# Six instead of four of 36 sampling taps by hat products, and the transformer stages spread anew over the tiles

### What is the reference?

```python
# 4 images of 32x32 pixels (1024 tokens), 64 channels; G=4 groups of HC=16, K2=9 taps: 36 taps per pixel
def deform_sample(img, offset, mask, dilation, pad):     # bilinear read of each tap at a learned position
    py = row + base_y + off[:, :, 0];  px = column + base_x + off[:, :, 1]
    y0, x0 = floor(py), floor(px);     wy, wx = py - y0, px - x0
    return (gather(y0, x0) * (1 - wy) * (1 - wx) + gather(y0, x0 + 1) * (1 - wy) * wx
            + gather(y0 + 1, x0) * wy * (1 - wx) + gather(y0 + 1, x0 + 1) * wy * wx) * mask
...
attn = softmax(einsum('bgnc,bgckn->bgnk', qf, ks_))      # over the 9 taps of a group
out = einsum('bgnk,bgckn->bgnc', attn, vs_)
x = x + out @ w_proj + b_proj
t = t + attention(layer_norm(t))                         # 4 heads over 1024 tokens
t = t + top2_of_8_experts(layer_norm(t))
```

### What was edited?

Tap 7 of groups 0 and 1 joins tap 8 of all four groups, so that images 1 to 3 fetch 30 taps a tile and have six products each (18 in all in place of 12). An entry of a tile is then loaded by two DMAs. The order of x and y spreads, shares and mixes on TensorE and of the hats on ScalarE is changed, so that the next product's parts come between those of the present one. The lists of the turns place products and sampling tiles differently.

```diff
-WHOLE = tuple(g * K2 + K2 - 1 for g in range(G))
+WHOLE_SETS = ((K2 - 1, G), (K2 - 2, 2))
+WHOLE = tuple(g * K2 + k for k, groups in WHOLE_SETS for g in range(groups))
...
@@ ScalarE
-            def hats(n):
+            def hats(n, axis):
...
-                    hats(n)
-                if n % NW < NW - 1:
-                    hats(n + 1)
+                    hats(n, 1)
+                    hats(n, 0)
                 for hf in range(2):
+                    if n % NW < NW - 1:
+                        hats(n + 1, 1 - hf)
                     act.wait_ge(s["mixed"], 4 * n + 2 * hf + 2)
                     act.activation(ov[:, hf, :], PB[:, :], ACT.Copy).then_inc(s["partial_kept"], 1)
...
-                act.dma_start(nbr[:, t % 2, K2 - 1::K2, 0:2 * HC], whole_entries[t]).then_inc(entry_loaded[t % 2], 16)
+                first = 0
+                for k, groups in WHOLE_SETS:
+                    act.dma_start(nbr[:, t % 2, k:k + (groups - 1) * K2 + 1:K2, 0:2 * HC],
+                                  whole_entries[t][:, first:first + groups, :]).then_inc(entry_loaded[t % 2], 16)
+                    first += groups
...
@@ TensorE, whole_taps
-                spread(first)
+                spread(first, 1)
+                spread(first, 0)
                 pe.wait_ge(s["kv_tokens_kept"], b)
+                pe.wait_ge(s["hat_ready"], 2 * first + 2)
+                share(first, 0)
                 for n in range(first, first + NW):
-                    pe.wait_ge(s["hat_ready"], 2 * n + 2)
-                    share(n, 0)
-                    if n < first + NW - 1:
-                        spread(n + 1)
-                    for i in range(1, 4):
-                        share(n, i)
-                        mix(n, i - 1)
-                    mix(n, 3)
+                    follows = n < first + NW - 1
+                    for i in range(4):
+                        if i < 3:
+                            share(n, i + 1)
+                        elif follows:
+                            pe.wait_ge(s["hat_ready"], 2 * n + 4)
+                            share(n + 1, 0)
+                        mix(n, i)
+                        if i < 2 and follows:
+                            spread(n + 1, 1 - i)
                     pe.wait_ge(s["partial_kept"], 2 * n + 2)
...
@@ VectorE, turn 0 (two products ahead of each of tiles 1, 2, before the first stage of image 2, and of 5, 6, 7)
-                for t in (1, 2):
-                    whole(2 * t - 2)
-                    whole(2 * t - 1)
-                    attend(0, t)
+                whole(0)
+                whole(1)
+                attend(0, 1)
+                whole(2)
+                whole(3)
+                attend(0, 2)
+                whole(4)
+                whole(5)
                 ch = Chain(dve, s["steps1"], 2 * S1 + 1)
                 statistics(2, ch)
...
-                for t in (5, 6):
-                    whole(NW + 2 * t - 10)
-                    whole(NW + 2 * t - 9)
-                    attend(0, t)
+                whole(6)
+                whole(7)
+                attend(0, 5)
+                whole(8)
+                whole(9)
+                attend(0, 6)
+                whole(10)
+                whole(11)
                 attend(0, 7)
@@ turn 1 (tile 2 ahead of the heads, tiles 3 to 6 in them, 7 at the end)
-                heads(0, 1, 2)
-                routed = route(0)
-                attend(1, 6)
-                experts(0, *routed)
+                attend(1, 2)
+                maxima(0, 0)
+                keep_row(0, 0)
+                for h in range(NH):
+                    if h < NH - 1:
+                        maxima(0, h + 1)
+                    attend(1, 3 + h)
+                    if h < NH - 1:
+                        keep_row(0, h + 1)
+                experts(0, *route(0))
                 attend(1, 7)
@@ turn 2
                 attend(2, 0)
-                heads(1, 2, 1)
-                routed = route(1)
+                maxima(1, 0)
+                keep_row(1, 0)
+                maxima(1, 1)
+                attend(2, 1)
+                keep_row(1, 1)
+                maxima(1, 2)
+                keep_row(1, 2)
+                maxima(1, 3)
+                attend(2, 2)
+                keep_row(1, 3)
+                attend(2, 3)
+                experts(1, *route(1))
+                whole(12)
+                attend(2, 4)
+                whole(13)
+                whole(14)
                 attend(2, 5)
-                experts(1, *routed)
-                for t in (6, 7):
-                    whole(2 * NW + 2 * t - 12)
-                    whole(2 * NW + 2 * t - 11)
-                    attend(2, t)
+                whole(15)
+                whole(16)
+                attend(2, 6)
+                whole(17)
+                attend(2, 7)
@@ turn 3
-                routed = route(2)
-                attend(3, 5)
-                experts(2, *routed)
-                attend(3, 6)
-                attend(3, 7)
+                experts(2, *route(2))
+                for t in (5, 6, 7):
+                    attend(3, t)
```

More of the change, by code:

```diff
@@ L446, in hats @@
                     act.wait_ge(s["weight_ready"], 8 * (n - 1))
[L447 to L454, removed]
+                hat = (y_hat, x_hat)[axis][n % 2]
+                for hf in range(2):
+                    i = 4 * n + 2 * (1 - axis) + hf
+                    act.wait_ge(s["spread_ready"], i + 1)
+                    act.activation(hat[:, 512 * hf:512 * hf + 512], (PD, PE)[hf][:, :], ACT.Abs, scale=-1.0, bias=column)\
+                        .then_inc(s["spread_read"], 1)
+                act.wait_ge(s["spread_read"], i + 1)
+                act.activation(hat, hat, ACT.Relu, scale=-1.0, bias=1.0).then_inc(s["hat_ready"], 1)
             def whole(n):
@@ L563, in sampling, with head @@
                 softmax_exp(t)
[L565 to L571, removed]
+            def head(c, h, t=None):
+                unit(c, 2 * h)
+                if t is not None:
+                    sampling(t)
+                unit(c, 2 * h + 1)
             def turn0():
@@ L580, in turn0 @@
                 sampling(0)
-                for t in (1, 2):
-                    whole(2 * t - 2)
-                    whole(2 * t - 1)
-                    sampling(t)
+                whole(0)
+                whole(1)
+                sampling(1)
+                whole(2)
+                whole(3)
+                sampling(2)
+                whole(4)
+                whole(5)
                 normalise(2)
@@ L592, in turn0 @@
                 mask_exp(2)
-                for t in (5, 6):
-                    whole(NW + 2 * t - 10)
-                    whole(NW + 2 * t - 9)
-                    sampling(t)
+                whole(6)
+                whole(7)
+                sampling(5)
+                whole(8)
+                whole(9)
+                sampling(6)
+                whole(10)
+                whole(11)
                 sampling(7)
@@ L610, in turn1 @@
                 stacks(0)
-                heads(0, 10)
+                sampling(10)
+                later_stacks(0)
+                for h in range(NH):
+                    head(0, h, 11 + h)
                 finish(0)
-                sampling(14)
                 sampling(15)
@@ L619, in turn2 @@
                 sampling(16)
-                heads(1, 17)
+                later_stacks(1)
+                head(1, 0, 17)
+                head(1, 1)
+                head(1, 2, 18)
+                head(1, 3, 19)
                 finish(1)
+                whole(12)
+                sampling(20)
+                whole(13)
+                whole(14)
                 sampling(21)
[L623 to L626, removed]
+                whole(15)
+                whole(16)
+                sampling(22)
+                whole(17)
+                sampling(23)
             def turn3():
@@ L631, in turn3 @@
                 sampling(24)
-                heads(2, 25)
+                later_stacks(2)
+                for h in range(NH):
+                    head(2, h, 25 + h)
                 finish(2)
@@ L769, in whole_taps, with spread @@
                 pe.wait_ge(s["pick_ready"], 4 * b)
[L771 to L782, removed]
+                def spread(n, axis):
+                    for hf in range(2):
+                        i = 4 * n + 2 * (1 - axis) + hf
+                        if i >= 2:
+                            pe.wait_ge(s["spread_read"], i - 1)
+                        for t in range(4):
+                            place = places[:, 4 * hf + t, n % NW, axis:axis + 1]
+                            last = pe.matmul((PD, PE)[hf][:, t * P:t * P + P], place.to_broadcast([P, P]), ident,
+                                             start=True, stop=True)
+                        last.then_inc(s["spread_ready"], 1)
                 def share(n, i):
@@ L1096, in positions @@
                 if b:
```

(61 more changed lines are left out.)

### What did one profiled run look like?

One profiled execution on the slowest core, in us unless ns is written; L12 is line 12 of the kernel. 1 busy time (PEld: TensorE's weight loads), 2 busy tenths in 40 slices (PEclk: granted clock), 3 DMA queues, 4 the chain that ended last, 5 costly groups with the idle time before them and its releaser, 6 DMA issues.

```text
span 1650.5 us, 13176 instructions
## 1 busy us (share of the span) xinstructions
PE 1018.7 (62%) x4405; PEld 438.0 (27%) x4405; DVE 1023.8 (62%) x1348; ACT 430.0 (26%) x699; POOL 1038.2 (63%) x1080
## 2 busy tenths in 40 slices
PE   3877875677439476734347745588547746107877
PEld 1535432343125221112221102343311103004213
DVE  5326678347664688567478745757578854934637
ACT  2323313222023232320132322121222321004451
POOL 7077777777777766777777777765666777740000
PEclk9987887878659567765565766588565765557797
DMA  3113222322222211212222121221211222210000
GB/s 140 56 55 115 59 56 55 117 55 56 61 54 84 85 46 47 56 53 56 59 53 54 55 56 51 61 49 44 50 43 47 56 55 54 61 30 1 0 1 7
DMA packets 69883, 90.53 MB, mean 55 GB/s; under 512 B 46400, under 2 KB 47424, under 8 KB 69568
## 3 DMA queue, kind: packets, MB, share of 16 engines
q0 software_dynamic: 33792, 69.27, 15.8%
q1 hardware_dynamic: 10880, 17.31, 3.0%
q10 hardware_dynamic: 25152, 3.15, 1.2%
HBM read 76.56 MB, written 13.11 MB: 54 GB/s over the span
## 4 chain that ended last, share of the span: by engine, by line
PE 26%; POOL 25%; DVE 25%; issue 17%; ACT 5%; DMA 1%; ACTq 0%; POOLq 0%; SPq 0%; DVEq 0%
POOL arena L358 25%; DVE arena L1189 4%; PE PA L884 3%; DVE pmax L1245 3%; DVE arena L1187 2%; DVE arena L1166 2%; DVE arena L1169 2%; PE PB L905 2%; DVE arena L1268 2%; PE PC L707 2%; PE PC L937 1%; PE PA L707 1%; PE PA L670 1%; PE PA L792 1%; DVE arena L1140 1%
## 5 line engine op out<-in xcount | busy, mean ns | idle before, releaser
L358 POOL DMA_INDIRECT arena<-neighbourhoods,arena x1056 | 1008.4, 955 | 421.3 <-issue 367.3
L543 ACT ACTIVATE arena<-PC 128x512 f32<-128x512 f32 x256 | 142.7, 596 | 255.5 <-PE PC L937 254.1
L1245 DVE TENSOR_REDUCE pmax<-PA 128x1 f32<-128x512 f32 x256 | 165.8, 687 | 51.4 <-PE PA L884 51.2
L884 PE MATMUL PA<-arena 96*128 96x512 bf16 x256 | 129.7, 530 | 97.6 <-DVE pmax L1245 55.4
L1166 DVE TENSOR_TENSOR arena<-arena,desk 128x2304 f32<-128x2304 f32 x32 | 81.7, 2554 | 143.6 <-issue 110.7
L937 PE MATMUL PC<-arena 99*128 99x512 bf16 x256 | 112.3, 485 | 88.5 <-ACT arena L543 74.5
L670 PE MATMUL PA<-const,arena 128*64 128x128 f32 (+1 forms) x128 | 27.8, 392 | 196.3 <-DVEq L1393 63.2
L1189 DVE TENSOR_REDUCE arena<-arena 128x64 f32<-128x2304 f32 x32 | 128.3, 4009 | 1.1
L1140 DVE TENSOR_TENSOR arena<-PA,arena 128x1024 f32<-128x1024 f32 x48 | 58.8, 1225 | 101.6 <-PE PC L792 89.4
L905 PE MATMUL PB<-arena 128*32 128x512 f32 x512 | 89.0, 782 | 6.7 <-ACT ov L538 5.5
L792 PE MATMUL PA<-arena 32*128 32x512 f32 x192 | 67.4, 784 | 29.1 <-DVE arena L1140 22.8
(11 more groups left out here) (239 smaller groups left out, 1598.1 us busy)
## 6 DMA issues: line engine op xcount, KB each, us to landing
arena<-neighbourhoods,arena POOLq DMA_INDIRECT x1056
neighbourhoods<-arena SPq DMA_DIRECT2D x8, 1280.0 KB, 5.3
arena<-taps_in SPq DMA_DIRECT2D x1, 2768.0 KB, 11.8
whole_entries<-arena ACTq DMA_DIRECT2D x12, 128.0 KB, 2.3
arena<-whole_entries ACTq DMA_DIRECT2D x24, 64.0 KB, 2.4
const<-consts_in SPq DMA_DIRECT2D x1, 1084.0 KB, 9.4
y_out<-arena SPq DMA_DIRECT2D x4, 256.0 KB, 2.7
arena<-select_in SPq DMA_DIRECT2D x1, 768.0 KB, 13.2
```

Of the source, the lines that this page charges most:

```text
L358: pool.indirect_dma_start(out=nbr[:, h, j, :], out_offset=None, in_=tables[b], in_offset=bass.IndirectOffsetOnAxis(ap=slot[:, h, j:j + 1], ...
L543: act.activation(PT[:, (u * T + m) % RING, :], t_bank[m % 2], ACT.Exp).then_inc(s["probs_ready"], 1)
L884: pe.matmul(s_bank[i % 2], qs[0:KS, q:q + P], ks[0:KS, k:k + 512], start=True, stop=True)\
L1245: V.tensor_reduce(pmax[:, i:i + 1], s_bank[i % 2], AX.X, ALU.max).then_inc(s["max_ready"], 1)
```

### How long did it take before?

| | before |
|---|---|
| median of three runs | 1653.1 us (1649.09 to 1653.41) |
| the profiled execution, its span | 1652.29 us, 1650.5 us |
| GpSimd busy | 1038.2 us (63%) |
| VectorE busy | 1023.8 us (62%) |
| TensorE busy (matmul) | 1018.7 us (62%) |
| ScalarE busy | 430.0 us (26%) |
| granted TensorE clock, mean | 0.706 |

### What was predicted before the run?

GpSimd's gathers were taken to bound stretches of attention tiles alone, TensorE those of hat products. Image terms of +35, -24, +12 and -20 us sum to +3 us; some 10 us off for TensorE working ahead gives 1646 us, range 1622 to 1670.

### Faster or slower?

The kernel now needs 4.1% more time.

The kernel after takes 1720.0 us (median of four runs, 1718.6 to 1721.6) against 1653.2 us before: ratio 1.0407, 95% interval 1.039 to 1.0424. The prediction was 1646 us, range 1622 to 1670, so it missed on the wrong side: 67 us slower.

The account below looks back on a forecast made before the run.

Parts of the forecast that it names:

- about 25 us of slack: Image 0 before the change: one VectorE wait of 24.80 us for gathers, counted as slack beside smaller ones.
- 44 us return in images 1 and 3: Images 1 and 3: forecast gains of 24 us from vanishing waits for gathers and 20 us from shorter gathers and smoother start.
- Image 0: predicted +35 us: Image 0's sampling: no gathers saved; two more pairs of products push the end of the stretch out by about 35 us.
- Image 1: predicted -24 us: End of image 1: faster tiles remove waits for gathers of 18.96 and 3.85 us, so -24 us.
- Image 2: predicted +12 us: Image 2: loses a 23.57 us wait, adds products (about 29 us) and a tile (16 us), spreads return some 10 us.
- the 10 us that the interleaved spreads were to return: Image 2: interleaved spreads return only some 10 us, because TensorE is nearly full already.
- Image 3: predicted -20 us: Image 3, paced by gathers: seven to eight tiles, 2.5 us less each, and a smoother start, -20 us.
- a smoother start: Image 3: part of its -20 us, beside 2.5 us less per tile; no size of its own given.
- a discount of 10 us: Whole kernel: some 10 us off the +3 us sum, since attend steps between pairs let TensorE work ahead.
- the stated other side: Four products of image 0 cost about 60 us, only 45 us return in images 1 and 3: 1670 us; slower 0.30.

### Why was the prediction wrong?

**Main cause.** The forecast let about 25 us of slack pay for part of the four products added while image 0 is sampled, and let 44 us return in images 1 and 3; the products were paid nearly in full, and the gathers returned much less than that. With the new lists and the 30 gathers kept, taking two of the six products per image out again brought 1720.0 us to 1627.9 us: six products in all, four of them while image 0 is sampled, cost 92 us. Of that, 64.7 us fell on the time up to the end of image 0's sampling (536.6 against 471.9 us), where no gather is saved. With four products, the cut of 48 gathers gave 38.9 us (1666.8 to 1627.9 us), and the new placement with the new order of spreads, at four products and 32 gathers, cost 12.6 us (1654.3 to 1666.8 us). The three steps lead from one kernel to the other, so their sum, 92.1 - 38.9 + 12.6 = 65.8 us, has to be the whole difference (66.8 us) but for the 1.1 us by which the kernel before was slower when it was timed again.

An image's turn is the stretch in which it is sampled, measured in the profiled executions from one VectorE add of the projection to the next. The last stretch, behind image 3, is 2.2 us shorter than before.

**Image 0: predicted +35 us, measured +64.4 us.** This is the step that failed most. The forecast took four products at 14 to 17 us, some 60 us, and let VectorE's wait of 24.80 us for the gathers of tile 4 take up part of them. A product did cost what was read from the trace: a pair took 30 to 34 us. But the wait was hardly slack. In the kernel before, ScalarE's exponential of that tile stands in its list behind the table copies of image 2's first stage. The last copy ended at 316.66 us, and the exponential then waited only 4.52 us for VectorE:

```profile
316.06 0.60 ACT L391 ACTIVATE arena<-PE 128x512 f32<-128x512 f32 x1 [0.32 <-PE PE L720]
321.18 0.23 ACT L487 ACTIVATE arena<-arena 128x36 f32<-128x36 f32 x1 [4.52 <-DVE arena L1176]
```

So earlier gathers could return about 4.5 us there and not 24.80. In the kernel after they were early, and the tile waited 20.43 us for the exponential in their place. From the first stage's statistics to VectorE's copy of the query tokens, the step behind tile 4, it was 70.4 us before (258.96 to 329.40 us) and 65.8 us after (299.06 to 364.85 us): 4.6 us returned. The copy before and after:

```profile
329.40 0.68 DVE L1080 TENSOR_SCALAR arena<-PB 128x512 f32<-128x512 f32 x1
...
364.85 0.68 DVE L1110 TENSOR_SCALAR arena<-PB 128x512 f32<-128x512 f32 x1
```

The two products ahead of the statistics moved them by 40.1 us, 7.9 us of it a wait for TensorE, whose transposes for this stage begin only when the products are done and no longer run beside a tile:

```profile
299.06 0.70 DVE L1038 BATCH_NORM_STATS2 small<-PA 128x6 f32<-128x512 f32 x1 [7.90 <-PE PA L696]
```

The two products ahead of tile 7 added 27.7 us between tiles 6 and 7. A pair of products and a tile take 46 to 49 us, as they did before the change (45 to 50 us), where the forecast had 43 to 46 us; with 45 us of gathers no slack arises there either.

**Image 1: predicted -24 us, measured -7.8 us.** That its waits for gathers would vanish was the failed step. The cut alone, with the new lists, gave 19.4 us, near what was forecast, but the new placement alone, with 32 gathers a tile, cost 11.5 us. The attention heads hold four tiles, 30 us apart, with one more now close ahead of them, while a tile's gathers take 37.5 us (30 at 1.25 us), so that the last one still waits:

```profile
778.30 2.55 DVE L1203 TENSOR_TENSOR arena<-arena,desk 128x2304 f32<-128x2304 f32 x1 [14.49 <-issue]
...
1416.62 2.55 DVE L1203 TENSOR_TENSOR arena<-arena,desk 128x2304 f32<-128x2304 f32 x1 [14.51 <-issue]
...
1536.31 2.55 DVE L1203 TENSOR_TENSOR arena<-arena,desk 128x2304 f32<-128x2304 f32 x1 [24.40 <-issue]
```

These are three waits of the kernel after, in image 1 and twice in image 3. In image 1 too a second condition stood behind the first: the wait of 19.86 us for gathers became one of 20.92 us for ScalarE's exponential. With the exponential moved ahead of the table copies the kernel took 1705.1 us in place of 1720.0 us, and image 1's turn came down by 13.0 us. The Trainium skill, in "TensorE: Matmul & The Clock Gate", section "Architectural detail: the array is 16× 32×32, not 1× 128×128", says that ScalarE and VectorE take their queues in strict order; this trace agrees, as an exponential of 0.23 us cost a wait of 20.92 us through what was listed ahead of it.

**Image 2: predicted +12 us, measured +17.2 us.** Two products cost 27.7 us (29 forecast), the new placement gave 8.8 us and the gather cut 1.7 us, together 10.5 us; the forecast had 7.6 us of it, from the wait of 23.57 us that vanished and one more tile of 16 us outside the heads. The term that failed is the 10 us that the interleaved spreads were to return, of which nothing is seen: with the old order of spreads image 2's turn took 380.8 us, against 386.2 us with the new.

**Image 3: predicted -20 us, measured -5.3 us.** The forecast gave a gain to the new placement ("a smoother start") beside that of the cut. The cut gave 14.6 us; with 32 gathers the new placement made this turn 11.2 us longer. Its tiles 5, 6 and 7 now stand in a row at the end, 15 us each, and the last waits 24.40 us, as it did before the change (24.75 us).

**The two credits for TensorE working ahead.** One was the 10 us for the interleaved spreads. With the old order of spreads the kernel took 1713.8 us, about 6 us less than with the new, so no gain is seen and a small loss is likely: TensorE's longest wait for VectorE's multiplies is 11.4 us in the new order and 5.8 us in the old. The other was a discount of 10 us, since tiles between pairs would let TensorE work ahead. No run tests it alone, but TensorE was busy for only 4.05 of 14.50 us beside a tile.

**What held.** A gather costs 1.25 us, TensorE is the fuller engine in products, and the stated other side was the right direction: four products at full price. It ended at 1670 us and not at 1720 us because it let 45 us return in images 1 and 3, where 13 us did, and had nothing for image 2, which took 17 us more.

### What carries over to other kernels?

A wait in the trace is slack only if nothing else is due at the same point: ask what the engine would wait for next if this one were gone, and look at where the other engines stand at the end of it. Work put into a stretch where nothing is taken out is to be priced in full, with no credit until the trace shows two engines idle at once. When a producer is made faster with only two slots ahead of the consumer, what counts is how evenly the consumer takes them; here, with gathers of 40 us a tile, one more tile close ahead of four that stand 30 us apart made image 1's turn 11.5 us longer, against the 19.4 us that the cut of gathers gave it.

### What did the runs show of the hardware beyond that?

What was left of TensorE's work ran slower when part of it was taken away. With three quarters of the spread matmuls left out, the granted clock over the second and third pair of products was 0.76 and 0.77, against 0.85 and 0.81 over the same pairs in the kernel after, and the mean share matmul went from 749 to 809 ns. The windows of that run:

```profile
205.60:236.60 31.00, 29.00 (x147) 10.94 (x148) 18.80 (x18) 11.24 (x16) 23.54 (x25) 0.76 0.22 58
251.60:281.00 29.40, 27.16 (x136) 8.98 (x136) 18.72 (x17) 6.71 (x10) 22.09 (x25) 0.77 0.23 56
```

A granted clock of 0.76 is time spent partly at 2.4 and partly at 1.2 GHz. The Trainium skill, in "TensorE: Matmul & The Clock Gate", section "What's actually happening", has the clock at one of these two levels, set by how active the engine has been; these windows agree with it only in part: the one at the lower clock had fewer matmuls per time (147 in 31.0 us against 196 in 34.1 us), but TensorE's busy share was a little higher in it (29.00 of 31.00 us against 31.18 of 34.10 us). That the cut of work caused the lower clock is not shown: with the products unchanged and only an exponential moved, the first pair ran at 0.79 in place of 0.90 (163 to 195 us):

```profile
163.00:195.00 32.00, 28.70 (x169) 12.92 (x170) 16.67 (x15) 9.52 (x14) 24.08 (x27) 0.79 0.21 57
...
163.00:195.00 32.00, 29.13 (x196) 14.01 (x196) 18.40 (x16) 11.90 (x16) 24.35 (x26) 0.90 0.23 58
```

Nor does the clock alone make a share slower: with the old order of spreads it took 811 ns, at a mean granted clock of 0.733 over the kernel against 0.729. The busy share, by which I had called TensorE full, hardly moved, so busy time alone does not tell how much of a stretch would go if work went.
